# Reordering three instruction queues in the steady stages of a gated delta-rule and mixture-of-experts kernel

## The chip, the cores and the metric

The kernel runs on one core of one Trainium2 chip. The metric is the device time of one execution in microseconds (us). Engines are called as the profile calls them: PE (matrix multiplication), DVE (vector), ACT (activation), POOL (general purpose) and SP, which here issues nearly all DMA transfers. Each engine takes its own instructions strictly in the order in which the program wrote them, and semaphores tie the five orders together.

## The reference

One block of a model, in float32, on 4 sequences of 256 tokens of width 256. The input is layer-normalised, and then goes through two branches whose results are added to it:

```python
x = x + attn(xn) + ffn(xn)
# attn: 16 key heads, 32 value heads, each of 128
mixed = silu(causal_conv1d(xn @ w_qkv, conv_w))           # 4 taps
q, k, v = split(mixed); q, k = l2norm(q), l2norm(k)
core = gated_delta_rule(q, k, v, g, beta)                 # a recurrence over 256 tokens
core = core * rsqrt(mean(core**2) + eps) * norm_weight * silu(xn @ w_z)
attn = core @ w_out
# ffn: 8 experts, top 2 of them, and a shared expert of width 1024
```

The recurrence is `St = St*exp(g); St = St + k (v - k St)*beta; o = q St`. The kernel computes it in matrix form: for each head it forms decayed key-key and query-key products, inverts a unit triangular matrix, and multiplies.

## The kernel before

The first 217 us make the layer norm, the routing and the experts. After that come nineteen iterations, `b` from -2 to 16, one for each key head (each with its two value heads and four sequences) with work of three heads in flight at once. In iteration `b` the kernel projects and convolves for head `b + 2` and `b + 1`, makes the products of head `b + 1`, inverts and applies head `b`, and multiplies head `b - 1` by `w_out`.

The order within an iteration is written out by hand. A string of item names exists for PE, one for ACT, one for DVE; each engine's program runs through its string and emits the instructions of each item. `ORDER`, `ORDER_A` and `ORDER_V` serve iterations 1 to 12; five others (`OWN`) serve the iterations at either end. The items that the text speaks of:

- `P0` to `P7`: projection pieces. On PE six matmuls of 512 columns (lines 1422 to 1424), on ACT the first tap of the convolution (line 1140), on DVE the other three taps (line 1262); `S0` to `S7` on ACT is the SiLU behind each.
- `Z0` to `Z3`: the same on PE for the gate, with a SiLU on ACT.
- `D0` to `D3`: DVE scans of the decays (line 1271); `E0` to `E3`: ACT scales them (line 1194).
- `SQ`, `SO`: on PE sums of squares by a matrix of ones (lines 1484, 1582), on DVE what is made of them, of keys and of outputs.
- `K0` to `K3`: on PE the products of keys and queries for one sequence (lines 1492, 1494); on DVE four instructions write them, decayed, into the tile `nm` (line 1299). DVE `Ki` waits for PE `Ki` and for ACT `Ei`.
- `LA1`, `LA2`, `LB1`, `LB2`: four steps on PE that join inverted 32x32 blocks into the inverse (lines 1513 to 1546), each followed by a copy on ACT.
- `U1`, `U2`, `N21`, `VT`, `O`: apply the inverse (lines 1558, 1566, 1502, 1574).
- `OUT0` to `OUT7`: the output projection on PE (line 1591), two additions into `acc` on DVE (lines 1386, 1389).
- `W`: the next head's weights are split into two parts, on ACT (line 1132) and POOL (line 1069).

One path leaves these engines. Once all sixteen DVE instructions of `K0` to `K3` in iteration `b` have written `nm` for head `b + 1`, SP sends its 32x32 diagonal blocks to DRAM (line 991) and fetches them in another layout (line 998). POOL inverts them in 62 dependent steps and turns the result (lines 1089, 1092, 1095). SP then writes it to DRAM (lines 1006, 1009) and fetches it back in two layouts (lines 1015, 1019). The first of the fetched pieces is what `LA1` of iteration `b + 1` waits for (the semaphore `turned_inverse_blocks_in`), and further pieces serve `LA2` and the later steps.

PSUM is used in two rings: three banks for the projection pieces, five for everything else. An item waits for the user of its bank three or five places before it in PE's order, until ACT or DVE has read that one out. The order of PE thus also decides which item waits for which reader; the waits are worked out by the program from the three strings.

Of the kernel before, what the change touches and what calls it, by code (L numbers as in the profile page):

```python
# [58 lines left out]
def build(nc, x, w_heads, w_out, w_b, w_a, dt_bias, A_log, norm_w, router_w, w_up, w_down, out):  # L59
# [6 lines left out]
    with ExitStack() as ctx:  # L66
# [701 lines left out]
        with ExitStack() as c3:  # L768
# [65 lines left out]

            ORDER = ("P4 Z0 Z1 SO SQ K0 OUT0 K1 Z2 Z3 P5 P6 K2 K3 LA1 OUT1 OUT2 LA2 P7 OUT3 LB1 OUT4 OUT5 OUT6 LB2 P0 "
                     "P1 U1_0 U1_1 N21_0 N21_1 U2_0 VT0 VT1 U2_1 P2 P3 VT2 OUT7 O0 O1 O2 VT3 O3").split()
            ORDER_A = ("P4 SQ E0 Z0 E1 Z1 SO E2 Z2 Z3 SK P5 E3 LA1 W LA2 S4 P6 LB1 LB2 S5 P7 S6 U1_0 U1_1 P0 S7 P1 U2_0 "
                       "VT0 S0 VT1 P2 U2_1 S1 P3 S2 O0 VT2 O1 O2 S3 O3 VT3").split()  # L840
            ORDER_V = ("D0 D1 P4 SO SQ D2 K0 OUT0 K1 D3 K2 K3 P5 OUT1 OUT2 OUT3 P6 OUT4 OUT5 OUT6 P7 N21_0 N21_1 P0 P1 "
                       "P2 OUT7 P3 O0 O1 O2 O3").split()
            RING_A, RING_V = ("LA1", "LA2", "LB1", "LB2", "U1", "U2", "VT"), ("SQ", "N21", "O", "SO", "OUT", "DN")

            def kind(item):
                return item.split("_")[0] if "_" in item else (item if item in ("LA1", "LA2", "LB1", "LB2", "SQ", "SK", "SO", "W") else
                                                               item.rstrip("0123456789"))
# [14 lines left out]
                ),  # L862
                0: (
                    ("SQ K0 Z0 K1 Z1 LA1 K2 Z2 LA2 K3 Z3 LB1 P4 LB2 P5 U1_0 U1_1 P6 N21_0 N21_1 P7 U2_0 U2_1 P0 O0 P1 O1 "
                     "P2 VT0 P3 VT1 O2 VT2 VT3 O3").split(),
                    ("SQ Z0 Z1 LA1 Z2 LA2 Z3 LB1 W P4 LB2 P5 S4 U1_0 U1_1 SK P6 S5 U2_0 U2_1 P7 S6 P0 S7 O0 P1 S0 O1 "
                     "P2 S1 VT0 P3 S2 VT1 O2 VT2 S3 VT3 O3").split(),
                    ("SQ K0 K1 K2 K3 P4 MIX3 P5 N21_0 N21_1 P6 P7 P0 O0 P1 O1 P2 P3 O2 O3").split(),
                ),
                NG - 3: (  # L870
                    ("Z0 SO P4 Z1 SQ Z2 K0 OUT0 K1 OUT1 Z3 K2 P5 K3 P6 OUT2 P7 LA1 OUT3 LA2 OUT4 LB1 OUT5 LB2 P0 OUT6 "
                     "U1_0 U1_1 N21_0 P1 N21_1 U2_0 P2 U2_1 P3 VT0 OUT7 VT1 O0 O1 O2 O3 VT2 VT3").split(),
                    ("SQ Z0 E0 Z1 P4 Z2 E1 SO Z3 E2 E3 W P5 LA1 S4 LA2 P6 LB1 S5 LB2 P7 S6 U1_0 P0 U1_1 SK S7 P1 U2_0 S0 "
                     "P2 S1 U2_1 P3 VT0 VT1 S2 O0 O1 O2 O3 VT2 S3 VT3").split(),
# [24 lines left out]
            class Iteration:  # L899


                def __init__(self, b, behind):
                    def present(order):
                        return [i for i in order if kind(i) in LATER or not (b == -2 or b == -1 and i == "SQ") and (b <= NG - 3 and (b > -2 or i != "W") if i in EARLY else
                                                     -1 <= b <= NG - 2 if kind(i) in FRONT else
                                                     b >= 1 if kind(i) in TAIL else 0 <= b <= NG - 1)]

                    self.b, self.odd, self.behind = b, b % 2, behind
                    self.items_te, self.items_a, self.items_v = (present(order) for order in OWN.get(b, (ORDER, ORDER_A, ORDER_V)))
                    pieces, ring_a, ring_v = ([i for i in self.items_te if kind(i) in kinds] for kinds in (("P", "Z", "G", "H"), RING_A, RING_V))  # L910
# [731 lines left out]
```

## Time and profile before

| | us |
|---|---|
| median of 3 runs | 1067.32 (1067.28 to 1067.89) |
| the profiled execution | 1067.28 |
| its span, first to last instruction | 1065.3 |
| PE busy | 1012.8 (95%) |
| DVE busy | 803.1 (75%) |
| ACT busy | 640.1 (60%) |
| POOL busy | 523.1 (49%) |

Busy time is the sum over an engine's instructions; it says how full an engine is, not whether its idle time matters. From 423.5 to 912.3 us, ten iterations of the common order, PE is busy for 485.41 of 488.80 us and DVE for 444.97. In that stretch the kernel runs at one rhythm, and questions of order are questions of what each of its periods waits for.

### The profile page before, as it was taken

To read this page: it belongs to the slowest core of one execution; us is meant where nothing else is said; L and a number is where in the kernel's file an instruction comes from. 1 tells how busy PE (TensorE), PEld (TensorE's weight loads), DVE (VectorE), ACT (ScalarE), POOL (GpSimd) and SP (SyncE) were. 2 spreads that over 40 slices of the span, in tenths; PEclk is the share of its full clock that TensorE was granted. 3 is DMA by queue.
4 is the path that set the end of the run, shared out by engine and by line. 5 is a ranking of instruction groups with operands and counts; after the bars stand their busy time and mean duration, and the time that the engine had idled before them with its cause. 6 is when DMAs were issued, how large, how long until landed. Compare 5 with 4: busy or idle time off the path is not lost.

```text
span 1065.3 us, 22259 instructions
## 1 busy us (share of the span) xinstructions
PE 1012.8 (95%) x8190; PEld 780.8 (73%) x8190; DVE 803.1 (75%) x1469; ACT 640.1 (60%) x1176; POOL 523.1 (49%) x1140
## 2 busy tenths in 40 slices
PE   4979999999998999999999999999999999998997
PEld 3755666667785868788787878787887878685866
DVE  4473332267789898998989898989889898988644
ACT  4423222224587768677877767776767777675642
POOL 4500000178274647484755657474847465554620
PEclk8989999999999999999999999999999999998989
DMA  9943110151333332515143333335151523333121
GB/s 321 394 152 112 45 40 25 65 159 60 59 119 48 120 70 98 127 41 128 60 109 76 93 85 122 58 111 110 59 127 52 116 65 103 78 91 58 31 40 48
DMA packets 183513, 103.16 MB, mean 97 GB/s; under 512 B 155632, under 2 KB 169584, under 8 KB 180080
## 3 DMA queue, kind: packets, MB, share of 16 engines
q1 hardware_dynamic: 181872, 97.55, 33.7%
q0 software_dynamic: 1536, 4.20, 1.2%
q8 instruction: 67, 1.10, 0.4%
q14 instruction: 38, 0.31, 0.1%
HBM read 79.77 MB, written 21.95 MB: 95 GB/s over the span
## 4 chain that ended last, share of the span: by engine, by line
PE 61%; DVE 13%; ACT 3%; issue 2%; DVEq 0%; ACTq 0%
PE rg L1591 10%; PE pj L1422 7%; PE pj L1424 6%; PE pj L1423 6%; PE rg L1558 6%; PE rg L1574 5%; DVE nm L1299 4%; DVE shared_down_or_conv L1262 3%; PE rg L1492 3%; DVE hidden_or_decays L1271 3%; PE rg L1566 3%; PE rg L1575 2%; PE rg L1502 2%; PE rg L1537 2%; PE rg L1546 2%
## 5 line engine op out<-in xcount | busy, mean ns | idle before, releaser
L1262 DVE SCALAR_TENSOR_TENSOR shared_down_or_conv<-pj,taps,shared_down_or_conv 128x510 f32<-128x510 f32 x372 | 275.5, 744 | 43.2 <-ACT shared_down_or_conv L1140 29.2
L1089 POOL TENSOR_TENSOR rows<-rows,shared_down_or_conv 128x126 f32<-128x126 f32 (+22 forms) x496 | 188.9, 381 | 110.5 <-DMA shared_down_or_conv<-n_scratch 72.7
L1092 POOL TENSOR_TENSOR rows<-rows 128x126 f32<-128x126 f32 (+22 forms) x496 | 197.0, 397 | 38.9
L1422 PE MATMUL pj<-xhi,whi 128*128 128x512 f32 x376 | 160.6, 427 | 1.6 <-DVE shared_down_or_conv L1262 1.6
L1424 PE MATMUL pj<-xhi,wlo 128*128 128x512 f32 x376 | 149.3, 397 | 0.0
L1423 PE MATMUL pj<-xlo,whi 128*128 128x512 f32 x376 | 149.1, 397 | 0.0
L1299 DVE SCALAR_TENSOR_TENSOR nm<-rg,wneg,hidden_or_decays 128x512 f32<-128x512 f32 (+1 forms) x256 | 138.0, 607 | 7.3 <-PE rg L1494 6.7
L1591 PE MATMUL rg<-wo,gated 128*128 128x256 f32 x512 | 130.1, 392 | 0.1
L1069 POOL TENSOR_TENSOR wlo<-wraw,whi 128x1536 fp32r<-128x1536 f32 x15 | 52.2, 3482 | 111.4 <-ACT whi L1132 111.4
L1591 PEld LDWEIGHTS rg<-wo,gated 128*128 128x128 f32 x512 | 95.1, 193 | 15.1 <-issue 1.3
L1140 ACT ACTIVATE shared_down_or_conv<-pj,taps 128x512 f32<-128x512 f32 x124 | 85.9, 692 | 22.9 <-PE pj L1424 18.1
L1422 PEld LDWEIGHTS pj<-xhi,whi 128*128 128x128 f32 x376 | 71.0, 189 | 21.4 <-DVE shared_down_or_conv L1262 3.0
L1424 PEld LDWEIGHTS pj<-xhi,wlo 128*128 128x128 f32 x376 | 71.1, 189 | 17.1
L1271 DVE TENSOR_TENSOR_SCAN hidden_or_decays<-hidden_or_decays,start 128x256 f32<-128x256 f32 x120 | 81.6, 729 | 0.5
L1423 PEld LDWEIGHTS pj<-xlo,whi 128*128 128x128 f32 x376 | 71.4, 190 | 13.4
L328 POOL TENSOR_TENSOR late_lo<-late_raw_or_hidden,late_hi 128x2048 fp32r<-128x2048 f32 x1 | 4.5, 4509 | 150.9 <-ACT late_hi L401 150.9
L1386 DVE SCALAR_TENSOR_TENSOR acc<-rg,fr,acc 128x256 f32<-128x256 f32 x128 | 61.1, 477 | 22.2 <-PE rg L1591 21.6
L1574 PE MATMUL rg<-nm,zz 128*128 128x256 f32 x256 | 76.5, 381 | 0.7 <-ACT zz L1226 0.7
L1234 ACT ACTIVATE vn<-rg,ssk 128x128 f32<-128x128 f32 x256 | 72.3, 379 | 0.7 <-PE rg L1502 0.7
L1492 PE MATMUL rg<-kq 128*128 128x512 f32 x128 | 67.2, 607 | 4.5 <-DVE f L1373 1.8
L1558 PE MATMUL rg<-vn,rf 128*128 128x128 f32 x512 | 65.9, 278 | 0.3 <-ACT rf L1220 0.3
L1194 ACT ACTIVATE hidden_or_decays<-hidden_or_decays 128x128 f32<-128x128 f32 x120 | 42.2, 413 | 39.8 <-DVE hidden_or_decays L1271 39.7
(238 smaller groups left out, 1994.1 us busy)
## 6 DMA issues: line engine op xcount, KB each, us to landing
hidden_or_decays<-eg_scratch SPq DMA_DIRECT2D x16, 1536.0 KB, 8.2
wraw<-w_heads SPq DMA_DIRECT2D x16, 776.0 KB, 4.4
w1a<-w_up SPq DMA_DIRECT2D x9, 1024.0 KB, 7.6
shared_down_or_conv<-n_scratch SPq DMA_DIRECT2D x32, 256.0 KB
w2a<-w_down SPq DMA_DIRECT2D x8, 512.0 KB
wo<-w_out SPq DMA_DIRECT2D x16, 256.0 KB
n_scratch<-nm SPq DMA_DIRECT2D x64, 64.0 KB
rt_scratch<-shared_down_or_conv SPq DMA_DIRECT2D x32, 128.0 KB
```

What stands on the lines that cost most here:

```text
L1089: gp.tensor_tensor(tmp, rb[:, 0:r, t:t + 1].to_broadcast([P, r, w]), nb[:, t:t + 1, t + 1:].to_broadcast([P, r, w]), ALU.mult).then_inc(el ...
L1092: gp.tensor_tensor(rb[:, 0:r, t + 1:], rb[:, 0:r, t + 1:], tmp, ALU.add).then_inc(elim, 1)
L1262: v.scalar_tensor_tensor(out=y, in0=it.pbank[item][:, :, 0:S - s], scalar=taps[par][:, piece(j)[0], KS - 1 - s:KS - s], in1=y, op0=ALU.mul ...
L1271: v.tensor_tensor_scan(decay, decay, start[:, 0:S], 0.0, ALU.mult, ALU.add).then_inc(decay_made, 1)
L1299: v.scalar_tensor_tensor(out=nm[par][:, bh, lo:lo + 2 * w].rearrange("p (w s) -> p w s", w=2), in0=bank, scalar=wneg[:, 2 * b_ + c, r:r + ...
L1422: te.matmul(bank, whi[par][w], xhi[:, k, cols], start=(k == 0), stop=False)
L1423: te.matmul(bank, whi[par][w], xlo[:, k, cols], start=False, stop=False)
L1424: ins = te.matmul(bank, wlo[par][w], xhi[:, k, cols], start=False, stop=(k == KD - 1))
L1492: te.matmul(bank[:], kq[:, i, 1, 0:P], kq[:, i, :, :].rearrange("p w s -> p (w s)"), start=True, stop=True)
L1558: ins = te.matmul(bank[:, q * P:(q + 1) * P], rf[:, 2 * m + c, :], vn[:, c * BH + m, :], start=True, stop=True)
L1574: te.matmul(bank[:, r * S:(r + 1) * S], zz[:, s, :], nm[odd][:, s, 0:S], start=True, stop=False)
L1591: ins = te.matmul(bank[:, r * D:(r + 1) * D], gated[:, r, t * P:(t + 1) * P], wo[:, r, :], start=True, stop=True)
```

## The change

The three strings of iterations 1 to 12 are replaced. On PE, `SO` comes first; `Z2`, `P5`, `Z3` stand between `OUT0` and `K2`; `OUT1`, `OUT2` come before `LA1`, and `K3` comes behind it; the tail interleaves `O` and `VT` in another way. ACT and DVE follow: among others DVE now takes `P5`, `OUT1` and `OUT2` ahead of `K3`. In iteration 0 the tail changes on PE and ACT (`O3` ahead of the last transposes), and in iteration 13 `SO` and `Z0` change places on PE. No item is added, removed or altered.

```diff
-            ORDER = ("P4 Z0 Z1 SO SQ K0 OUT0 K1 Z2 Z3 P5 P6 K2 K3 LA1 OUT1 OUT2 LA2 P7 OUT3 LB1 OUT4 OUT5 OUT6 LB2 P0 "
...
+            ORDER = ("SO P4 Z0 SQ Z1 K0 K1 OUT0 Z2 P5 Z3 K2 OUT1 OUT2 P6 P7 LA1 K3 LA2 OUT3 OUT4 LB1 OUT5 LB2 P0 OUT6 "
+                     "U1_0 U1_1 N21_0 N21_1 P1 U2_0 P2 P3 U2_1 VT0 OUT7 O0 VT1 O1 O2 O3 VT2 VT3").split()
...
-            ORDER_V = ("D0 D1 P4 SO SQ D2 K0 OUT0 K1 D3 K2 K3 P5 OUT1 OUT2 OUT3 P6 OUT4 OUT5 OUT6 P7 N21_0 N21_1 P0 P1 "
...
+            ORDER_V = ("SO D0 D1 SQ P4 K0 D2 OUT0 K1 P5 OUT1 K2 D3 OUT2 K3 P6 OUT3 OUT4 OUT5 P7 OUT6 N21_0 P0 N21_1 P1 "
...
```

On PE, before, in iteration 3: the last rows of `P6`, then `K2`, `K3` and the head of `LA1`. `kq` holds keys and queries, `rg` is the ring of five banks; the names in brackets are the semaphores waited for.

```order
L1424 MATMUL pj<-xhi,wlo 128x512
L1492 MATMUL rg<-kq 128x512 [waits nm_made,kqv_made]
L1494 MATMUL rg<-kq 128x256 [waits nm_made]
L1492 MATMUL rg<-kq 128x512 [waits rv_emptied,kqv_made]
L1494 MATMUL rg<-kq 128x256 [waits nm_made]
L1513 MATMUL rg<-hidden_or_decays,nm 32x32 [waits nm_made,turned_inverse_blocks_in]
L1515 MATMUL rg<-p,nm 32x32
```

The same engine and iteration now: the end of `P7`, the head of `LA1`, and, after its other rows, its last one with `K3` and the head of `LA2`.

```order
L1424 MATMUL pj<-xhi,wlo 128x512
L1513 MATMUL rg<-hidden_or_decays,nm 32x32 [waits rv_emptied,turned_inverse_blocks_in,nm_made]
...
L1515 MATMUL rg<-p,nm 32x32
L1492 MATMUL rg<-kq 128x512 [waits nm_made,kqv_made]
L1494 MATMUL rg<-kq 128x256 [waits nm_made]
L1524 MATMUL rg<-rf,p 32x32 [waits rv_emptied,ra_emptied,odd_inverse_blocks_in]
```

`K3` has moved from in front of `LA1` to behind it.

On DVE, before: from `K1` to `K3` (a `K` is two rows of line 1299; line 1271 is `D3`) and the first row of `P5`.

```order
L1299 SCALAR_TENSOR_TENSOR nm<-rg,wneg,hidden_or_decays 128x512 x2
L1299 SCALAR_TENSOR_TENSOR nm<-rg,wneg,hidden_or_decays 128x256 x2
L1271 SCALAR_TENSOR_TENSOR hidden_or_decays<-hidden_or_decays,start 128x256 x2
L1299 SCALAR_TENSOR_TENSOR nm<-rg,wneg,hidden_or_decays 128x512 x2
L1299 SCALAR_TENSOR_TENSOR nm<-rg,wneg,hidden_or_decays 128x256 x2
L1299 SCALAR_TENSOR_TENSOR nm<-rg,wneg,hidden_or_decays 128x512 x2
L1299 SCALAR_TENSOR_TENSOR nm<-rg,wneg,hidden_or_decays 128x256 x2
```

Now: the end of `P5`, `OUT1`, `K2`, `D3`, `OUT2`, `K3` and the first row of `P6`.

```order
L1262 SCALAR_TENSOR_TENSOR shared_down_or_conv<-pj,taps,shared_down_or_conv 128x2x253
L1386 SCALAR_TENSOR_TENSOR acc<-rg,fr,acc 128x256
L1389 SCALAR_TENSOR_TENSOR acc<-rg,fr,acc 128x256
L1299 SCALAR_TENSOR_TENSOR nm<-rg,wneg,hidden_or_decays 128x512 x2
L1299 SCALAR_TENSOR_TENSOR nm<-rg,wneg,hidden_or_decays 128x256 x2
L1271 SCALAR_TENSOR_TENSOR hidden_or_decays<-hidden_or_decays,start 128x256 x2
L1386 SCALAR_TENSOR_TENSOR acc<-rg,fr,acc 128x256
L1389 SCALAR_TENSOR_TENSOR acc<-rg,fr,acc 128x256
L1299 SCALAR_TENSOR_TENSOR nm<-rg,wneg,hidden_or_decays 128x512 x2
L1299 SCALAR_TENSOR_TENSOR nm<-rg,wneg,hidden_or_decays 128x256 x2
L1262 SCALAR_TENSOR_TENSOR shared_down_or_conv<-pj,taps,shared_down_or_conv 128x2x255
```

`P5`, `OUT1` and `OUT2` have moved ahead of the last product `K3`.

## Rows read from the trace of the kernel before

**Rows 1.** Windows: start and end; length; busy us (and count) of each engine, PEclk
```profile
423.50:912.30 488.80, 485.41 (x4551) 387.38 (x4550) 444.97 (x787) 360.73 (x678) 297.41 (x679) 1.00 0.36 92
521.57:570.28 48.71, 48.71 (x458) 38.91 (x457) 44.70 (x80) 36.36 (x69) 29.41 (x68) 1.00 0.37 92
```

**Rows 2.** Waits of PE, 423 to 912 us: total, times, longest
```profile
PE rg L1513 <- DVE nm L1299: 2.9, 4, 1.6
```

**Rows 3.** Timeline of PE, iteration 5: start, length, instruction [idle before it]
```profile
524.81 1.03 PE L1591 MATMUL rg<-wo,gated 128*128 128x256 f32 x4
525.68 1.02 PE L1492 MATMUL rg<-kq 128*128 128x512 f32 x2
...
530.48 0.40 PE L1422 MATMUL pj<-xhi,whi 128*128 128x512 f32 x1
...
531.89 0.39 PE L1422 MATMUL pj<-xhi,whi 128*128 128x512 f32 x1
...
532.58 1.02 PE L1492 MATMUL rg<-kq 128*128 128x512 f32 x2
...
533.87 1.02 PE L1492 MATMUL rg<-kq 128*128 128x512 f32 x2
...
535.25 0.21 PE L1513 MATMUL rg<-hidden_or_decays,nm 32*32 32x32 f32 x1
...
536.38 1.99 PE L1591 MATMUL rg<-wo,gated 128*128 128x256 f32 x8
```

**Rows 4.** Timeline of PE, first row of `LA1` in iterations 2, 6, 12, 13
```profile
388.48 0.18 PE L1513 MATMUL rg<-hidden_or_decays,nm 32*32 32x32 f32 x1 [0.50 <-DVE nm L1299]
...
583.97 0.21 PE L1513 MATMUL rg<-hidden_or_decays,nm 32*32 32x32 f32 x1
...
880.08 0.18 PE L1513 MATMUL rg<-hidden_or_decays,nm 32*32 32x32 f32 x1 [1.57 <-DVE nm L1299]
...
934.15 0.21 PE L1513 MATMUL rg<-hidden_or_decays,nm 32*32 32x32 f32 x1
```

**Rows 5.** Timeline of DVE, rows that end with `K3`, iterations 1, 5, 11
```profile
338.34 4.27 DVE L1299 SCALAR_TENSOR_TENSOR nm<-rg,wneg,hidden_or_decays 128x512 f32<-128x512 f32 x8
...
534.08 4.29 DVE L1299 SCALAR_TENSOR_TENSOR nm<-rg,wneg,hidden_or_decays 128x512 f32<-128x512 f32 x8
...
829.88 2.96 DVE L1299 SCALAR_TENSOR_TENSOR nm<-rg,wneg,hidden_or_decays 128x256 f32<-128x256 f32 x6
```

**Rows 6.** Timeline of SP: blocks out; last transfer that `LA1` needs, iterations 6, 12
```profile
538.39 2.91 SPq L991 DMA_DIRECT2D n_scratch<-nm  x4
...
580.93 0.73 SPq L1015 DMA_DIRECT2D p<-rt_scratch  x1
...
876.71 0.77 SPq L1015 DMA_DIRECT2D p<-rt_scratch  x1
```

**Rows 7.** Timeline of POOL: first step and closing copy of one inversion
```profile
547.34 0.24 POOL L1089 TENSOR_TENSOR rows<-rows,shared_down_or_conv 128x31 f32<-128x31 f32 x1 [4.33 <-DMA shared_down_or_conv<-n_scratch]
...
576.37 1.14 POOL L1095 COPY shared_down_or_conv<-rows 128x512 f32<-128x512 f32 x1
```

**Rows 8.** Timeline of PE, first `K0` of all
```profile
217.38 1.10 PE L1492 MATMUL rg<-kq 128*128 128x512 f32 x2 [1.25 <-PEq L237]
```

**Rows 9.** Timeline of DVE, the `K0` that belongs to it
```profile
219.00 2.19 DVE L1299 SCALAR_TENSOR_TENSOR nm<-rg,wneg,hidden_or_decays 128x512 f32<-128x512 f32 x4 [2.42 <-PE rg L1494]
```

**Rows 10.** The page, costliest groups: busy, mean ns of one, idle before
```profile
L1262 DVE SCALAR_TENSOR_TENSOR shared_down_or_conv<-pj,taps,shared_down_or_conv 128x510 f32<-128x510 f32 x372 | 275.5, 744 | 43.2 <-ACT shared_down_or_conv L1140 29.2
L1386 DVE SCALAR_TENSOR_TENSOR acc<-rg,fr,acc 128x256 f32<-128x256 f32 x128 | 61.1, 477 | 22.2 <-PE rg L1591 21.6
```

**Rows 11.** Timeline of DVE, end of iteration 0
```profile
321.83 0.75 DVE L1364 SCALAR_TENSOR_TENSOR gated<-rg,nwneg,zs 128x512 f32<-128x512 f32 x1 [2.32 <-ACT sq L1244]
```

**Rows 12.** Timeline of PE, `LA1` of iteration 14
```profile
979.72 0.23 PE L1513 MATMUL rg<-hidden_or_decays,nm 32*32 32x32 f32 x1 [3.92 <-DVE nm L1299]
```

**Rows 13.** Windows around it, columns as in rows 1
```profile
878.50:885.00 6.50, 4.93 (x172) 4.30 (x172) 6.39 (x13) 2.57 (x4) 1.62 (x1) 1.00 0.75 103
979.80:986.30 6.50, 5.83 (x73) 4.87 (x74) 2.54 (x5) 1.84 (x3) 0.00 (x0) 0.50 0.59 84
```

More of the change, by code:

```diff
@@ L832, in build @@
             FIRST_ROWS = 12
-            ORDER = ("P4 Z0 Z1 SO SQ K0 OUT0 K1 Z2 Z3 P5 P6 K2 K3 LA1 OUT1 OUT2 LA2 P7 OUT3 LB1 OUT4 OUT5 OUT6 LB2 P0 "
-                     "P1 U1_0 U1_1 N21_0 N21_1 U2_0 VT0 VT1 U2_1 P2 P3 VT2 OUT7 O0 O1 O2 VT3 O3").split()
-            ORDER_A = ("P4 SQ E0 Z0 E1 Z1 SO E2 Z2 Z3 SK P5 E3 LA1 W LA2 S4 P6 LB1 LB2 S5 P7 S6 U1_0 U1_1 P0 S7 P1 U2_0 "
-                       "VT0 S0 VT1 P2 U2_1 S1 P3 S2 O0 VT2 O1 O2 S3 O3 VT3").split()
-            ORDER_V = ("D0 D1 P4 SO SQ D2 K0 OUT0 K1 D3 K2 K3 P5 OUT1 OUT2 OUT3 P6 OUT4 OUT5 OUT6 P7 N21_0 N21_1 P0 P1 "
+            ORDER = ("SO P4 Z0 SQ Z1 K0 K1 OUT0 Z2 P5 Z3 K2 OUT1 OUT2 P6 P7 LA1 K3 LA2 OUT3 OUT4 LB1 OUT5 LB2 P0 OUT6 "
+                     "U1_0 U1_1 N21_0 N21_1 P1 U2_0 P2 P3 U2_1 VT0 OUT7 O0 VT1 O1 O2 O3 VT2 VT3").split()
+            ORDER_A = ("SQ SO P4 E0 Z0 E1 Z1 P5 E2 Z2 W SK S4 LA1 E3 P6 LA2 Z3 S5 LB1 P7 S6 LB2 U1_0 P0 U1_1 S7 P1 S0 P2 "
+                       "U2_0 U2_1 S1 P3 O0 VT0 O1 VT1 S2 O2 O3 VT2 S3 VT3").split()
+            ORDER_V = ("SO D0 D1 SQ P4 K0 D2 OUT0 K1 P5 OUT1 K2 D3 OUT2 K3 P6 OUT3 OUT4 OUT5 P7 OUT6 N21_0 P0 N21_1 P1 "
                        "P2 OUT7 P3 O0 O1 O2 O3").split()
@@ L864, in build @@
                     ("SQ K0 Z0 K1 Z1 LA1 K2 Z2 LA2 K3 Z3 LB1 P4 LB2 P5 U1_0 U1_1 P6 N21_0 N21_1 P7 U2_0 U2_1 P0 O0 P1 O1 "
-                     "P2 VT0 P3 VT1 O2 VT2 VT3 O3").split(),
-                    ("SQ Z0 Z1 LA1 Z2 LA2 Z3 LB1 W P4 LB2 P5 S4 U1_0 U1_1 SK P6 S5 U2_0 U2_1 P7 S6 P0 S7 O0 P1 S0 O1 "
-                     "P2 S1 VT0 P3 S2 VT1 O2 VT2 S3 VT3 O3").split(),
+                     "VT0 P2 VT1 P3 O2 O3 VT2 VT3").split(),
+                    ("SQ Z0 Z1 LA1 Z2 LA2 Z3 LB1 W P4 LB2 P5 S4 U1_0 U1_1 SK P6 S5 U2_0 U2_1 P7 S6 P0 S7 O0 P1 S0 O1 VT0 "
+                     "P2 S1 VT1 P3 S2 O2 O3 VT2 S3 VT3").split(),
                     ("SQ K0 K1 K2 K3 P4 MIX3 P5 N21_0 N21_1 P6 P7 P0 O0 P1 O1 P2 P3 O2 O3").split(),
@@ L870, in build @@
                 NG - 3: (
-                    ("Z0 SO P4 Z1 SQ Z2 K0 OUT0 K1 OUT1 Z3 K2 P5 K3 P6 OUT2 P7 LA1 OUT3 LA2 OUT4 LB1 OUT5 LB2 P0 OUT6 "
+                    ("SO Z0 P4 Z1 SQ Z2 K0 OUT0 K1 OUT1 Z3 K2 P5 K3 P6 OUT2 P7 LA1 OUT3 LA2 OUT4 LB1 OUT5 LB2 P0 OUT6 "
                      "U1_0 U1_1 N21_0 P1 N21_1 U2_0 P2 U2_1 P3 VT0 OUT7 VT1 O0 O1 O2 O3 VT2 VT3").split(),
```

## The prediction, before the result was known

> **What bounds the kernel now.** I read the windows first, to see how full each engine is where the changed order rules, then PE's waits, then the timelines around the one item that waits. In the ten iterations from 423.5 to 912.3 us PE is busy 485.41 of 488.80 us, and in iteration 5 for all of its 48.71 us; DVE is busy 44.70 of those [rows 1]. So PE's queue is the bound: about 48.7 us an iteration, whatever its order, unless it waits. It waits at one item only, `LA1`, for 2.9 us in ten iterations [rows 2]. The profile names the DVE line 1299 as releaser, but `LA1` waits for several semaphores at once, and line 1299 had long passed the writes whose bank it needs. The last to come was the landing of the line-1015 transfer.
>
> That transfer ends the path through DRAM and POOL. For the passage from iteration 5 to 6, `K3` ends on DVE at 534.08 + 4.29 = 538.37 [rows 5]; SP starts at once, at 538.39 [rows 6]. POOL's first step comes at 547.34, after a wait for the fetched blocks, and its copy ends at 576.37 + 1.14 = 577.51 [rows 7]. SP has issued the last transfer that `LA1` needs by 580.93 + 0.73 = 581.66 [rows 6], and `LA1` runs at 583.97 [rows 4]. The legs are 9.0 + 30.1 + 4.2 + 2.3 = 45.6 us. Nothing of an iteration's other work stands in them.
>
> How long must this path be? From the end of `K3` to the end of that issue I find 42.9 to 44.6 us over eleven passages (iterations 1 to 12), mean 43.8; the passage above has 43.3 and the last one 877.48 - 832.84 = 44.6 [rows 5, 6]. From there to `LA1` it took 2.1 to 2.6 us in the six passages in which `LA1` really waited, mean 2.4; the last is 880.08 - 877.48 = 2.6 [rows 4, 6]. Together 46.2 us, between 45.0 and 47.2. The time available is 45.6 in the passage shown, so the path is just about as long as the schedule allows. `LA1` to `LA1` over ten iterations is (880.08 - 388.48) / 10 = 49.16 us [rows 4], against PE's 48.71: 0.45 us an iteration is all that better order could win back from it.
>
> **The change part by part.** Only order moves, so the sums of busy time stay. What matters is where `K3` and `LA1` now stand.
>
> *The new loop.* Before, PE issued `K3` ahead of `LA1`, so a late `LA1` did not delay the `K3` of the same iteration. Now `K3` is queued behind it. `LA1` of iteration b cannot run before the inverse blocks land; `K3` of b cannot run before `LA1` of b; the blocks for iteration b + 1 cannot leave before DVE has done `K3` of b. That is a closed loop, once round per iteration, and no iteration can be shorter than it. Its length: `LA1` holds PE for 536.38 - 535.25 = 1.13 us [rows 3]. From the start of a `K` on PE to the start of its DVE part it takes 219.00 - 217.38 = 1.62 us where DVE was waiting for it [rows 8, 9], and the DVE part takes 2.19 [rows 9]. So 4.94 us from `LA1` to the end of `K3`, then 46.2 us of path: 51.1 us per iteration, against 49.16 now. That is 1.97 us more for each of the ten steps from `LA1` of iteration 2 to that of iteration 12: +19.7 us.
>
> *DVE's queue ahead of `K3`.* It gains `P5` (3 x 0.744) and `OUT1` and `OUT2` (4 x about 0.477), 4.1 us in all [rows 10]. On PE `LA1` itself comes later within the iteration by one piece (531.89 - 530.48 = 1.41) and two `OUT` (525.68 - 524.81 = 0.87 each), and earlier by one `K` (533.87 - 532.58 = 1.29) [rows 3]: +1.86. Had PE not been put into the loop at all, DVE alone would take 4.1 - 1.86 = 2.3 us from a path with no slack. The two effects do not add: both make the end of `K3` late against `LA1`. Counting positions from before, where `K3` ended 538.37 - 535.25 = 3.1 us after `LA1` started, DVE would end it 5.4 us after; but with iterations of 51.1 us DVE has 51.1 - 44.7 = 6.4 us of idle time and catches up, and then PE's 4.94 decides. I take 4.94 and keep 5.4 for the range (+0.4 x 10 = +4 us).
>
> *Entry.* In iteration 0 `O3` moves ahead of the last transposes on PE and ACT. DVE waited 2.32 us for that square [rows 11], and I take the whole of it as gained. DVE then reaches the end of `K3` in iteration 1 at 342.61 - 2.3 + 4.1 = 344.4, and `LA1` of iteration 2 comes 46.2 later at 390.6, against 388.48 [rows 4, 5]: +2.1. If nothing is gained it is +4.4.
>
> *Exit.* Iteration 13 keeps its order but for `SO` and `Z0`, with `K3` ahead of `LA1`. From `LA1` of 12 to that of 13 took 934.15 - 880.08 = 54.07 us [rows 4]. The path needs 4.94 + 46.2 = 51.1, so PE's queue decides there, and it is shorter by the 1.86 that now stand ahead of `LA1` in iteration 12, less some 0.3 of new waits: -1.5. Behind it nothing changes.
>
> *New small waits.* `SO` now follows `O3` with two transposes between them and needs the ACT square of `O3`; `LB2` follows `LB1` with one `OUT` between instead of three, and needs ACT's copy. I put about 0.1 and 0.6 us on them, an estimate from the spacing of these items; in iterations of the common order PE has 51.1 - 48.7 = 2.4 us to hide them in, ahead of `LA1`'s release. Without that cover they would cost 0.7 x 11 = 8 us. The move of `W` on ACT ahead of `LA1`, and of `E3` and `P6` ahead of the copies of `LA2`, end in the same slack: `E3` follows the copy of `LA1` and is done before PE's `K3`, if narrowly.
>
> The sum: 19.7 + 2.1 - 1.5 = +20.3. The profiled execution took 1067.28 (a span of 1065.3 and 2.0 around it), the median of the runs is 1067.32: **1087.6 us**.
>
> **A rival from the clock.** PE would stand idle up to 51.1 - 48.7 = 2.4 us at each `LA1`, about 1.7 after the small waits. The granted clock of the stretch behind the 1.57 us wait at 880.08 stayed at 1.00; behind the 3.92 us wait at 979.72 it was 0.50 for the next 6.5 us, which is 1.2 of 2.4 GHz [rows 4, 12, 13]. So the new wait lies between a wait that kept the clock and one that lost it. If the clock fell each time, `LA1` and the PE part of `K3` would take twice as long, 1.13 + 1.62 us more at most, on the loop: 53.9 an iteration, +27 us over the forecast, **1115 us**. The Trainium skill (TensorE: Matmul & The Clock Gate, section on what is actually happening) says the gate is set by how busy the array has recently been, so that a wait can slow the work behind it; by that rule this rival is the outcome if 1.7 us of idle time counts as not busy, and the trace agrees in kind at 979.72, not at 880.08.
>
> **The other rivals.** *The loop does not bind.* If the path through DRAM and POOL were shorter at its new place in the iteration, by 2 us or more, PE's queue would decide again. Then the waits at `LA1` go (10 x 0.45 = 4.5) and the exit gives 1.5: **1061 us**, faster. For it: the nine microseconds before POOL's first step are mostly transfers, and they move some 4 us to where other transfers may be fewer. Against it: the inversion's 30.1 us have no transfer in them, and none of eleven passages came under 45.0. *Half of it.* With every passage as short as the shortest, 45.0, the iteration is 49.9: +7.8 in place of 19.7, +0.9 at the entry and -1.5 at the exit, **1074 us**. *No change*: the loop at just 49.2 us, needing a path of 44.2, so below the shortest: 1067.
>
> The other side of the forecast has the longest passages: 47.2 gives 52.1 an iteration, +29.8, +3.1 and -1.5: 1099 us; with DVE at 5.4 it is 1103.
>
> **How the numbers follow.** A few runs of this kernel tell a difference from none at about 0.2%, here 2.1 us. The loop as computed, 1078 to 1098: 0.66. Half of it, about 1074: 0.10. The clock rival, or longer for another reason, beyond 1098: 0.13. The loop does not bind, 1061: 0.07. No change: 0.04. Faster is thus 0.07, same 0.04, slower 0.89. The likeliest time is 1087.6, and the range from 1074 to 1102 leaves out the two cases at and below no change (0.11) and most of the clock rival (about 0.09).
>
> **What would show it.** In the changed profile: `LA1` starts 51.1 us apart from iteration 2 to 12, with PE idle 1 to 2.5 us before it in nearly every one; PE's waits put tens of microseconds, not 2.9, on line 1513; DVE's `K3` ends 4.9 us after `LA1` starts, and `LA1` follows 46 us after that. POOL's inversion still takes 30 us. The granted clock stays at 1.00 from 423 to 950 us. The forecast is wrong if `LA1` comes without idle time before it, or if the waits sit on other lines, such as `SO` (1582) or `LB2` (1546), by more than 1 us an iteration; a path of under 44.5 us would refute its main term, and a clock of 0.50 inside the common iterations would name the clock rival.

## The result, and the profile after

| | before | after |
|---|---|---|
| median of the timed runs, us | 1067.3 | 1083.8 (1083.0 to 1088.4) |
| ratio to before | | 1.0168, 95% interval 1.0135 to 1.0200 |
| the profiled execution, its span | 1067.28, 1065.3 | 1077.03, 1075.2 |
| `LA1` to `LA1`, iterations 2 to 12 | 49.16 | 51.03 |

The change makes the kernel slower by 16.5 us; 20.3 had been forecast. The profiled execution of the changed kernel is only 9.75 us longer than that of before. That is an accident of the part in front of the heads, which the change doesn't touch: its first `K0` starts at 209.46 us, against 217.38 [rows 8]; the first `K0` of the twelve versions run later starts at 217.2 to 219.5, so the early one is the exception. The whole distance is there already at one product on DVE (line 537), 57.43 - 49.56 = 7.87 us; before, then after:

```profile
57.43 0.69 DVE L537 TENSOR_TENSOR hidden_or_decays<-pu,sg 128x512 f32<-128x512 f32 x1 [7.05 <-remote]
49.56 0.69 DVE L537 TENSOR_TENSOR hidden_or_decays<-pu,sg 128x512 f32<-128x512 f32 x1 [2.11 <-PE pu L655]
```

In before DVE stood idle for 7.05 us there, for a cause that the profile doesn't name, and PE later for 6.52 us up to 74.01. In that idle time PE's granted clock fell to 0.50, from 71.7 to 78.4 us; in after the same stretch of the program has 1.00. The delay was thus there before the clock fell, and the clock isn't what made the 8 us. Windows (start and end; length; busy us and count of PE, PEld, DVE, ACT, POOL; PEclk, DMA share, GB/s), before:

```profile
71.70:78.40 6.70, 4.39 (x12) 3.61 (x13) 5.26 (x9) 2.58 (x5) 0.00 (x0) 0.50 0.00 0
```

and after, that stretch and then the ten iterations of the common order:

```profile
63.80:70.50 6.70, 6.09 (x30) 4.98 (x30) 5.75 (x10) 2.78 (x5) 0.00 (x0) 1.00 0.47 157
410.60:920.90 510.30, 496.13 (x4564) 390.99 (x4563) 448.60 (x791) 359.34 (x682) 297.95 (x680) 1.00 0.35 88
```

I therefore count from the first `K0`, and there the two traces differ by the amount that the medians show: 1075.2 - 209.5 = 865.7 us to the end of the span, against 1065.3 - 217.4 = 847.9, so +17.8. PE is now busy 496.13 of 510.30 us, where it was 485.41 of 488.80 [rows 1]. That is 14 us without work instead of 3.4, and also 11 us more of busy time for nearly as many instructions (4564 against 4551), so some of them last longer. Line 1422, for one, now takes 436 ns on average, against 427; that small stalls of the new order are counted in here is my reading, not shown. The timeline of PE shows the distance between iterations: the first rows of `LA1` of iterations 2, 6, 7 and 12, and the `K3` behind it in iteration 6.

```profile
380.87 0.21 PE L1513 MATMUL rg<-hidden_or_decays,nm 32*32 32x32 f32 x1
...
584.30 0.18 PE L1513 MATMUL rg<-hidden_or_decays,nm 32*32 32x32 f32 x1 [1.02 <-DVE nm L1299]
...
585.43 1.13 PE L1492 MATMUL rg<-kq 128*128 128x512 f32 x2
...
634.80 0.18 PE L1513 MATMUL rg<-hidden_or_decays,nm 32*32 32x32 f32 x1 [0.29 <-DVE nm L1299]
...
891.16 0.18 PE L1513 MATMUL rg<-hidden_or_decays,nm 32*32 32x32 f32 x1 [1.76 <-issue]
```

(891.16 - 380.87) / 10 = 51.03 us an iteration, against 49.16 [rows 4]. Of the +17.8, 18.7 lie there; 0.3 lie ahead of it, from the first `K0` to `LA1` of iteration 2; -0.9 between `LA1` of 12 and of 13, and -0.3 behind.

One passage of the path, from iteration 6 to 7, on DVE (`K3`), SP, POOL and SP again:

```profile
587.03 2.19 DVE L1299 SCALAR_TENSOR_TENSOR nm<-rg,wneg,hidden_or_decays 128x512 f32<-128x512 f32 x4 [1.00 <-PE rg L1494]
...
589.25 1.95 SPq L991 DMA_DIRECT2D n_scratch<-nm  x4
592.68 1.13 SPq L998 DMA_DIRECT2D shared_down_or_conv<-n_scratch  x2
...
598.31 0.24 POOL L1089 TENSOR_TENSOR rows<-rows,shared_down_or_conv 128x31 f32<-128x31 f32 x1 [13.66 <-DMA shared_down_or_conv<-n_scratch]
...
627.21 1.14 POOL L1095 COPY shared_down_or_conv<-rows 128x512 f32<-128x512 f32 x1
...
631.78 0.83 SPq L1015 DMA_DIRECT2D p<-rt_scratch  x1
```

Read as a chain: `LA1` starts at 584.30; PE's `K3` stands behind it at 585.43; DVE waited 1.00 us for that and ends `K3` at 589.22, 4.92 us after `LA1` started. SP takes it up at 589.25, POOL at 598.31; its copy ends at 628.35; SP has issued the last piece by 632.61, and `LA1` runs at 634.80, 45.6 us after the end of `K3`. POOL is idle for 13.66 us before its first step: it waits for the loop too, and is not what is full. The sum 4.92 + 45.6 is the 50.5 between these two `LA1`. It is so in any order, whatever PE waits for, since the two parts are cut at the same points; that the loop sets the pace has to come from the experiments.

PE's waits from 423 to 930 us (total, times, longest), where before had only one entry worth naming [rows 2]:

```profile
PE rg L1513 <- DVE nm L1299: 3.8, 5, 1.2
PE rg L1546 <- issue: 3.2, 10, 0.3
PE rg L1484 <- ACT sqk L1188: 2.7, 9, 0.3
PE rg L1513 <- issue: 2.0, 2, 1.8
```

`LA1` accounts for 3.8 + 2.0 = 5.8 us here, not for the 18.7 that the iterations grew by. The growth must therefore be mostly somewhere else in PE's queue, and the experiments had to say whether the loop or that queue sets the 51.03.

### The profile page after: what moved, and what is told of

It is laid out like the page before. It is cut to its first block, busy times and chain, and to the rows that moved or that the text cites. A ratio compares the mean times of both kernels' runs of the same rounds, so it can differ in the third digit from the quotient of the medians.

```text
span 1075.2 us, 22259 instructions
## 1 busy us (share of the span) xinstructions
PE 1018.8 (95%) x8190; PEld 781.0 (73%) x8190; DVE 803.7 (75%) x1469; ACT 634.6 (59%) x1176; POOL 522.2 (49%) x1140
## 4 chain that ended last, share of the span: by engine, by line
PE 54%; DVE 12%; ACT 7%; issue 4%; POOL 2%; DMA 1%; SPq 0%; DVEq 0%; ACTq 0%
PE rg L1591 8%; PE pj L1422 5%; PE rg L1558 5%; PE rg L1574 5%; PE pj L1424 5%; PE pj L1423 5%; DVE nm L1299 4%; DVE shared_down_or_conv L1262 4%; PE rg L1492 3%; PE rg L1566 3%; ACT vn L1234 3%; PE rg L1575 2%; ACT sqk L1188 2%; PE rg L1537 2%; PE rg L1494 2%
## 5 line engine op out<-in xcount | busy, mean ns | idle before, releaser
L1422 PE MATMUL pj<-xhi,whi 128*128 128x512 f32 x376 | 163.9, 436 | 0.9 <-DVE shared_down_or_conv L1262 0.9
L1386 DVE SCALAR_TENSOR_TENSOR acc<-rg,fr,acc 128x256 f32<-128x256 f32 x128 | 61.0, 477 | 25.2 <-PE rg L1591 24.7
L1558 PEld LDWEIGHTS rg<-vn,rf 128*128 128x128 f32 x512 | 63.8, 191 | 4.0 <-ACT rf L1220 0.7
L1364 DVE SCALAR_TENSOR_TENSOR gated<-rg,nwneg,zs 128x512 f32<-128x512 f32 x64 | 46.4, 746 | 26.3 <-ACT sq L1244 18.5
L1389 DVE SCALAR_TENSOR_TENSOR acc<-rg,fr,acc 128x256 f32<-128x256 f32 x128 | 62.0, 484 | 4.5
```

What stands on the lines that cost most here:

```text
L1422: te.matmul(bank, whi[par][w], xhi[:, k, cols], start=(k == 0), stop=False)
L1558: ins = te.matmul(bank[:, q * P:(q + 1) * P], rf[:, 2 * m + c, :], vn[:, c * BH + m, :], start=True, stop=True)
```

## The experiments

In all of them I took three numbers from the trace: the mean distance of `LA1` from iteration 2 to 12 (the period); how long the path from the end of `K3` to the next `LA1` was; and PE's own queue. For the last I took, for each pair of neighbouring items in PE's order, the shortest distance between their starts over the common iterations, and added these up: an iteration in which no item waits longer than it must. It gave 48.68 us for before, as the full iteration of [rows 1] has it, and 50.06 for after. What the mean distances have above these lies almost wholly ahead of `LA1` and between `LA2` and the item behind it, the two items that wait for blocks of the inverse: 0.33 and 0.12 us an iteration in before, 0.63 and 0.25 in after. The kernel before stood at 1067.8 to 1068.9 in these comparisons.

### Closing the loop alone

The one exchange on PE in before that makes the loop:

```diff
-P5 P6 K2 K3 LA1 OUT1
+P5 P6 K2 LA1 K3 OUT1
```

> The kernel before with one item moved on PE alone: K3 from directly ahead of LA1 to directly behind it. Theory loop (LA1, K3 on PE, K3 on DVE, transfers and inversion, LA1 of the next iteration close a loop of 4.9 + 46.0 us): LA1 to LA1 becomes 51 us, about +1.8 for each of ten to eleven iterations, 1083 to 1088 us. Theory queue (the changed kernel is slower because PE's own queue, without any wait for the inverse, grew from 48.7 to 50.1 us through the new places of SO, SQ, LB2 and K3): this kernel keeps those places but for K3, and should come at 1067 to 1070 us.

Measured: 1093.5 us against 1067.9, ratio 1.0217 (1.0159 to 1.0275), period 51.23. Waits of PE from 390 to 903 us, and its first and last `LA1` there:

```profile
PE rg L1513 <- DVE nm L1299: 19.9, 11, 2.9
```

```profile
390.72 0.18 PE L1513 MATMUL rg<-hidden_or_decays,nm 32*32 32x32 f32 x1 [1.94 <-DVE nm L1299]
...
902.99 0.18 PE L1513 MATMUL rg<-hidden_or_decays,nm 32*32 32x32 f32 x1 [1.48 <-DVE nm L1299]
```

This is the picture that I had forecast for the change: every `LA1` waits, 1.8 us on average. The one exchange costs more than the whole change, and more than the 1083 to 1088 expected for the loop. With PE idle that long the granted clock fell four times, behind the `LA1` at 390.7, 645.3, 697.1 and 800.2 us; two of the four windows, columns as above:

```profile
698.40:701.70 3.30, 3.30 (x7) 1.89 (x7) 0.67 (x1) 1.88 (x2) 1.34 (x1) 0.50 0.24 37
800.80:804.20 3.40, 3.40 (x44) 2.21 (x38) 0.00 (x0) 1.97 (x2) 0.30 (x1) 0.50 0.42 57
```

So the rival from the clock is real, for this kernel: a stretch of 3.3 to 3.4 us at 1.2 of 2.4 GHz behind four of eleven `LA1`, and none at all in the common iterations of the change. In these four iterations `K3` ended 5.6 to 6.5 us after `LA1` started instead of 4.92, 5.1 us in all, on the loop. That is close to the 5.5 us by which e1 went beyond its upper end of 1088.

### The same exchange with a short path

If the loop is what costs, the exchange must be free once the path has slack. I cut the inversion to 21 of its 31 steps, which leaves the inverse incomplete, first in before (no exchange), then together with the exchange.

```diff
-NELIM = 2 * (C32 - 1) + 4
+NELIM = 2 * 21 + 4
...
-for t in range(C32 - 1):
+for t in range(21):
```

> The kernel before with the same 21 of 31 elimination steps (the inverse is left incomplete). Both theories: the waits at LA1 and LA2, 0.37 us an iteration by the trace, go, and PE's queue of 48.7 us decides: 1062 to 1064 us. The distance between this kernel and the changed one with the same cut is what the order costs PE's own queue: 10 to 11 times 1.38 us, 13 to 15 us, by theory queue and by theory loop alike.

> The kernel before with K3 behind LA1 on PE and with 21 of the 31 elimination steps (the inverse is left incomplete). Theory loop: with some 9 us taken from the loop it is 42 us long and binds nothing; what stays is the 0.2 us that K3's new place costs PE's queue, so the same as the kernel before with that cut, 1056 to 1060 us, although the same move costs 25 us with the whole inversion. If the move itself costs something else (a bank, the granted clock), the time stays 10 us or more above 1057.

Measured: 1056.7 (ratio 0.9884, 0.9842 to 0.9925) and 1056.1 (0.9886, 0.9854 to 0.9919), both with a period of 48.71 us. Window of e4 from `LA1` of 2 to that of 12:

```profile
387.50:874.50 487.00, 487.00 (x4561) 388.98 (x4560) 446.88 (x791) 363.49 (x680) 216.03 (x480) 1.00 0.36 92
```

PE is busy for all of the 487.00 us. The exchange that costs 25.6 us with the full inversion costs nothing, -0.6, with the short one: the loop is shown, and with it that PE's queue of before is 48.7 us. e4 gained more than expected, 11 us and not 4 to 6. Its profiled execution, against that of before, puts 4.5 of it in these ten iterations, as computed from [rows 1, 4]; 2.0 ahead of them; and 4.8 behind them, where the `LA1` of iteration 14 no longer waits its 3.9 us [rows 12]. I had read that wait and not counted it as something that the path owns.

### The change with a short path

The same cut of the inversion in the changed kernel.

> The changed kernel with 21 of the 31 elimination steps of POOL (the inverse is left incomplete), some 6 us off the path. Theory loop: the period falls from 51.0 to PE's own 50.1 and no further, 1073 to 1077 us, with no idle time before LA1 or LA2. Theory queue: the waits at LA1 and LA2 are 0.75 us an iteration and would go too, but if the growth of PE's queue is the whole loss, the time falls only by what the waits are above those of before (0.4 an iteration), to 1078 to 1081.

Measured: 1072.5 us, ratio 1.0043 (1.0023 to 1.0063), period 50.15. Against after, its profiled execution has 8.8 us less in the ten iterations and 3.9 less behind them. PE's waits, 423 to 912 us:

```profile
PE rg L1546 <- issue: 3.2, 10, 0.3
PE rg L1484 <- ACT sqk L1188: 2.9, 10, 0.3
```

No `LA1` waits. The loop is gone, and yet an iteration takes 50.15 us, where before's order with the same cut takes 48.71. In the medians the two differ by 15.8 us. This is the second thing in the change: a longer queue on PE, by 1.4 us an iteration, whatever the path does. It refuted my "about 48.7 us an iteration, whatever its order".

### The two halves of the change, each with the full and the short path

The new strings differ from the old in a middle (`K0` to `P1`: what is done about `K3` and `LA1`) and in the ends (`SO`, `SQ`, the tail of `O` and `VT`). Before with the new ends:

```diff
-P4 Z0 Z1 SO SQ K0 OUT0 K1
+SO P4 Z0 SQ Z1 K0 OUT0 K1
...
-U2_0 VT0 VT1 U2_1 P2 P3 VT2 OUT7 O0 O1 O2 VT3 O3
+U2_0 P2 P3 U2_1 VT0 OUT7 O0 VT1 O1 O2 O3 VT2 VT3
```

and before with the new middle:

```diff
-K0 OUT0 K1 Z2 Z3 P5 P6 K2 K3 LA1 OUT1 OUT2 LA2 P7 OUT3 LB1 OUT4 OUT5 OUT6 LB2 P0 P1 U1_0 U1_1 N21_0 N21_1 U2_0
+K0 K1 OUT0 Z2 P5 Z3 K2 OUT1 OUT2 P6 P7 LA1 K3 LA2 OUT3 OUT4 LB1 OUT5 LB2 P0 OUT6 U1_0 U1_1 N21_0 N21_1 P1 U2_0
```

with ACT and DVE to match.

> The kernel before with only the two ends of the changed order: SO first with SQ behind Z0, and the tail P2 P3 U2_1 VT0 OUT7 O0 VT1 O1 O2 O3 VT2 VT3, on all three engines; the middle, with K3 ahead of LA1 and P5 behind K3 on DVE, stays as before. PE's own queue should grow by about half of the 1.4 us, to 49.1 to 49.4 us an iteration (SO and SQ apart, and a wait for the squares of the keys). By theory loop this is the small part of the loss, 1068 to 1074 us; by theory queue with the ends as its main cause, 1078 or more.

> The kernel before with only the middle of the changed order (from K0 to P1, with K3 behind LA1 and P5, OUT1, OUT2 ahead of DVE's K3); both ends as before. Earlier runs had each of two things alone at the full size of the loss: K3's place (51.2 us an iteration) and the two ends (50.5). If they are two limits of which the longer counts, this kernel has the loop's 51.0 and comes at 1083 to 1092 us. If their costs add up, it lacks the ends' share and comes at 1072 or less.

> The same middle with 21 of the 31 elimination steps (the inverse is left incomplete), so that the loop binds nothing. What is left is PE's queue. If the ends make its growth, this one is at 48.9 to 49.2 us an iteration (K3 behind LA1 0.2, the wait at LB2 0.3), 1058 to 1062 us. If the middle makes it, it stays near 50.1 and 1072 us, where the changed kernel was with the same cut.

> The two ends alone with 21 of the 31 elimination steps (the inverse is left incomplete). The ends alone had no wait at LA1 and cost 17 us. If that is PE's own queue and the reader of its banks, shortening the inversion changes nothing in the common iterations: 50.5 us each, and the time falls only by what the cut gives at iterations 14 and 15 (4 to 7 us), 1077 to 1081 us. If the inverse was behind it after all, 1060.

Measured, medians in us and the period behind each:

| order | full inversion | cut inversion |
|---|---|---|
| before | 1067.8, 49.16 | 1056.7, 48.71 |
| new ends (e7, e12) | 1084.6, 50.51 | 1081.3, 50.51 |
| new middle (e10, e11) | 1094.7, 52.09 | 1063.7, 49.25 |
| both, the change (after, e3) | 1083.8, 51.03 | 1072.5, 50.15 |

The ratios of the four runs to before are 1.0143 (1.011 to 1.0175), 1.0110 (1.0078 to 1.0142), 1.0220 (1.0186 to 1.0254) and 0.9952 (0.9929 to 0.9975). The last row of the table is no sum of the two above it. The new middle is slow mainly with the full inversion: that is the loop, with 0.5 us an iteration of queue. The new ends are slow either way: that is PE's queue. Three of the four medians lay just above what was expected of them: e10 at 1094.7 against 1083 to 1092, e11 at 1063.7 against 1058 to 1062, e12 at 1081.3 against 1077 to 1081. The change has both, and the period is about the longer of the two limits, not their sum: a longer queue on PE fills time that it would have stood idle ahead of `LA1`.

PE's waits in e7, 394 to 900 us, and one `P3`:

```profile
PE pj L1422 <- DVE shared_down_or_conv L1262: 5.5, 10, 0.6
PE rg L1484 <- ACT sqk L1188: 3.0, 10, 0.3
```

```profile
516.71 0.50 PE L1422 MATMUL pj<-xhi,whi 128*128 128x512 f32 x1 [0.56 <-DVE shared_down_or_conv L1262]
```

No wait at `LA1`; 0.56 us at each `P3`, for DVE to read out the bank of an earlier piece, and 0.30 at each `SQ`. These are 0.85 of the 1.80 us by which the queue grew from 48.71; the rest is spread in steps too small for a wait to be shown. But the wait at `P3` belongs to this mixture of old and new and not to the change: in after and in e3 line 1422 is not among the waits, and from `P2` to `P3` the shortest distance is 1.48 us as in before, against 2.19 here. (In the new middle DVE takes `P0` ahead of `N21_1`, in e7 still behind it.) Without these 0.7 us the new ends are worth about 1.1 us an iteration. I had forecast 1068 to 1074 for e7, which was the same error as in the prediction: the ends were taken as free.

In e10 the loop shows as it does in e1; waits from 394 to 915 us, one `LA1`, and the window behind it:

```profile
PE rg L1513 <- DVE nm L1299: 7.2, 5, 2.0
PE rg L1513 <- issue: 6.9, 3, 2.4
PE rg L1546 <- issue: 3.2, 10, 0.3
```

```profile
446.89 0.18 PE L1513 MATMUL rg<-hidden_or_decays,nm 32*32 32x32 f32 x1 [2.01 <-DVE nm L1299]
```

```profile
446.90:457.10 10.20, 10.20 (x172) 7.21 (x172) 6.29 (x12) 4.61 (x9) 0.14 (x2) 0.50 0.41 59
```

For 10.2 us after that wait the granted clock was 0.50, and the same after 552.8; after 395.8 and 709.8 it was so for 3.4 us. The median of e10 is the slowest of all. (Its profiled execution, 1101.4, is also the longest of its five runs, so the period of 52.09 is on the high side.)

### Opening the loop again

In the change, `K3` and `OUT2` exchanged on PE and on DVE, so that `K3` is back ahead of `LA1`:

```diff
-K2 OUT1 OUT2 P6 P7 LA1 K3 LA2
+K2 OUT1 K3 P6 P7 LA1 OUT2 LA2
...
-D3 OUT2 K3 P6
+D3 K3 OUT2 P6
```

> The changed kernel with K3 and OUT2 exchanged on PE and on DVE, so that K3 is ahead of LA1 again and OUT2 fills the place between LA1 and LA2. Theory loop: the loop is open, what is left is PE's own queue of 50.1 us, so 0.9 us less for each of ten iterations than in the changed kernel: 1073 to 1077 us, with LA1 to LA1 at 50.1 to 50.3. Theory queue: K3 has no part in it, 1082 to 1085. A third possibility, that DVE's longer queue ahead of K3 (P5, OUT1) keeps the path late all the same, would show as idle time before LA1 and 51 us.

Measured: 1093.8 us, ratio 1.0248 (1.0200 to 1.0296), period 51.29. Both theories missed, since both held that the loop would be open. It was not. (The third possibility on record, a late path and 51 us, had the period, but not what makes the path late, nor the place of the idle time.) DVE's waits (385 to 903 us), its row of `K3` in one iteration, and the two rows of ACT that it waits for:

```profile
DVE nm L1299 <- ACT hidden_or_decays L1194: 14.9, 10, 3.3
```

```profile
545.27 2.19 DVE L1299 SCALAR_TENSOR_TENSOR nm<-rg,wneg,hidden_or_decays 128x512 f32<-128x512 f32 x4 [1.55 <-ACT hidden_or_decays L1194]
```

```profile
542.75 0.18 PE L1513 MATMUL rg<-hidden_or_decays,nm 32*32 32x32 f32 x1 [0.24 <-DVE nm L1299]
...
543.99 0.61 ACT L1203 COPY p<-rg 128x512 f32<-128x512 f32 x1 [2.51 <-PE rg L1515]
544.48 0.69 ACT L1194 ACTIVATE hidden_or_decays<-hidden_or_decays 128x128 f32<-128x128 f32 x2
```

`LA1` runs on PE at 542.75, its copy on ACT stands next, behind that `E3` (line 1194), and DVE's `K3` needs `E3`: it ends at 547.46, 4.7 us after `LA1` started, as in the change (4.9). The string of ACT closes the same loop by itself: it has `LA1 E3`, where before had `E3 LA1`. So the change closes the loop twice, on PE and on ACT. The version has a second cost, which comes of the same late `K3`: on PE `OUT3` now waits for DVE to read out the bank of `K3`, and the shortest distances add up to 50.77 us, against 50.06 in the change. PE's waits, 423 to 912 us:

```profile
PE rg L1591 <- DVE nm L1299: 4.2, 6, 1.0
```

The trace explains only a part of the median, too: its execution, 1085.2 us, was the fastest of four, the others took 1093.7 to 1098.7, and what these had more is not known. A version with `E3` ahead of `LA1` too was not run, so it stays open what the new order would be worth with both strands opened; the column of the cut inversion puts it at no less than some 1 us an iteration behind before.

### Is there something to win on the other side

If the path bounds before by 0.45 us an iteration, then an earlier `K3` should win it. `OUT0` moved from in front of `K1` to behind `K3`, on PE and DVE:

```diff
-SQ K0 OUT0 K1 Z2 Z3 P5 P6 K2 K3 LA1
+SQ K0 K1 Z2 Z3 P5 P6 K2 K3 OUT0 LA1
```

> The kernel before with OUT0 moved behind K3 on PE (directly ahead of LA1, which so keeps its place) and on DVE. K3 then ends some 1.2 us earlier against LA1 (OUT0 is 0.95 us and a reciprocal of 0.24 on DVE). Theory path (what LA1 waits for is the end of K3 plus 46 us): the 0.37 us of waits an iteration at LA1 and LA2 mostly go, 1063 to 1065 us, 3 to 4 less than before. Theory queue: PE's own queue is the same, no difference beyond the 0.4 us an iteration of either theory, and the same time if what LA1 waits for is not set by K3: 1067.

Measured: 1068.0, ratio 1.0000 (0.9981 to 1.0019), where 1063 to 1065 was expected. `K3` did end 0.9 us earlier against `LA1` (2.04 us after it instead of 2.94), and the waits at `LA1` fell from 2.9 to 1.3 us. The period stayed at 49.13. Waits of PE, 423 to 912 us:

```profile
PE rg L1513 <- DVE nm L1299: 1.3, 3, 0.8
PE pj L1422 <- ACT zs L1167: 0.6, 2, 0.4
```

What `LA1` gave back, other waits partly took. By the distances between starts the period is 0.46 us above PE's 48.67: about 0.18 ahead of `LA1`, where before had 0.33, 0.11 behind `LA2` and 0.13 behind `P5` and `P6`. The path grew as well: from the end of `K3` to the next `LA1` it took 47.1 us on average, against 46.2 in before.

The other candidate is the new tail of iteration 0, where `O3` stands ahead of the last transposes. Alone, and together with the move of `OUT0` (the string of PE; ACT's is changed to match):

```diff
-P2 VT0 P3 VT1 O2 VT2 VT3 O3
+VT0 P2 VT1 P3 O2 O3 VT2 VT3
```

> The kernel before with the new tail of iteration 0 alone. Together with OUT0's move it seemed to give 2 us, with LA1 of iteration 1 2.6 us earlier against the first K0. If DVE's late start into iteration 1 is what that iteration waits for, 1064.5 to 1066.5 us against a before of 1067.5; if the 46 us from K3 of iteration 0 decide, no difference.

> The kernel before with OUT0 behind K3, and the new tail of iteration 0 (O3 ahead of the last transposes on PE and ACT), which is part of the change. The second edit takes a wait of 2.3 us from DVE at the end of iteration 0; in the changed kernel LA1 of iteration 1 came 0.45 us earlier against the first K0. Expected: 0.5 to 2 us below the kernel with OUT0 alone, 1061 to 1064 us, if DVE is what iteration 1 waits for; no difference between the two if PE is.

Measured: 1066.7 against 1068.9, ratio 0.9975 (0.9957 to 0.9993); and 1066.0, ratio 0.9986 (0.9963 to 1.0009). The first is the one version with the whole inversion that came out faster than before, by 0.25%; for the second 1061 to 1064 had been expected. In e6 the first `K0` and `LA1` of iteration 1:

```profile
218.27 1.10 PE L1492 MATMUL rg<-kq 128*128 128x512 f32 x2 [1.25 <-PEq L237]
...
337.67 0.18 PE L1513 MATMUL rg<-hidden_or_decays,nm 32*32 32x32 f32 x1 [0.59 <-DVE nm L1299]
```

They are 119.4 us apart, against 121.8 in before: the 2.3 us that the prediction took as gained in iteration 0 are gained. So part of the change is worth having by itself.

## Why the prediction came out, point by point

The time (1087.6, measured 1083.8), the sign and the range held, and so did the loop as the main cause. What missed was the length of PE's queue, the entry term, the signs in the profile, and the price of one rival.

- **The path, 46.2 us.** Right: 46.02 on average over the eleven passages of after, from 45.2 to 47.05. The inversion with its copy takes 30.2 us as before, and the stretch of transfers ahead of POOL's first step hardly shrank in its new place, 9.0 us on average against 9.3.
- **`LA1` to the end of `K3`, 4.94 us.** Right: 4.92 in nine of the ten iterations from 2 to 11, 5.07 in the other. DVE did catch up, as argued; the 5.4 of the wider range did not come.
- **The period, 51.1 us, +19.7 in ten.** 51.03 and +18.7. e1 and e8 show the mechanism: 25.6 us with the path full, nothing with it short. In the change itself the loop is worth less than the forecast had it, 0.9 us an iteration (51.03 against 50.15 in e3), because PE's queue had grown beneath it.
- **Entry, +2.1.** Mis-sized: +0.3. `K3` of iteration 1 ended 0.9 us later, counted from the first `K0`, where I had 1.8, and the path behind it took 45.3 us, at the short end of its spread. I had taken DVE's queue as what decides in that iteration; `K3` ended 5.03 us after `LA1` of iteration 1, so it was PE.
- **Exit, -1.5.** It was -0.9, and behind it -0.3 more.
- **"About 48.7 us an iteration, whatever its order."** Wrong. The work is the same, but the shortest distances between items add up to 50.06 us in after. The small waits were put at 0.7 us; with what does not show as a wait PE's queue grew by 1.4 us. By items, the pieces of the two ends need about 1.1 us more, the middle 0.3. Three of them can be seen in after: `SQ` waits for ACT's squares of the keys, `LB2` starts after 0.32 us of idle time behind the one `OUT` that now parts it from `LB1`, and an `O` matmul that would have started some 0.2 us earlier does so only when ACT has read out the bank of `VT0`, at 557.84 + 1.13 = 558.97:

```profile
557.84 1.13 ACT L1234 ACTIVATE vn<-rg,ssk 128x128 f32<-128x128 f32 x4
...
565.01 1.98 ACT L1188 ACTIVATE sqk<-kq 128x2048 f32<-128x2048 f32 x1
```

```profile
558.67 0.38 PE L1575 MATMUL rg<-nm,zz 128*128 128x128 f32 x2
559.11 0.67 PE L1574 MATMUL rg<-nm,zz 128*128 128x256 f32 x2
...
567.14 1.07 PE L1484 MATMUL rg<-sqk,ones 128*32 128x512 f32 x8 [0.30 <-ACT sqk L1188]
...
592.55 0.35 PE L1546 MATMUL rg<-rf,zz 64*64 64x64 f32 x5 [0.32 <-issue]
```

- **What hid the miss.** The longer queue cost almost nothing here, since the loop at 51.1 was longer still: it ate the idle time ahead of `LA1`. That is why the time came out close and the picture did not. I had written that PE would be idle 1 to 2.5 us before nearly every `LA1` and that tens of microseconds would be put on line 1513; it is idle for more than 0.3 us before five of ten, and the waits are 5.8 us. Someone who had checked the forecast by these signs alone would have refuted it, and been wrong on the mechanism. That the time came so close is in part luck: where the forecast picture did appear, in e1, the clock fell too, and the time was 1093.5.
- **The clock rival.** It didn't come in after: 1.00 throughout the common iterations. The longer queue left less idle time; that this is the reason is likely and not shown. In e1 and e10, with before's ends, it did, in part; they are 10 us slower than the change. The Trainium skill (TensorE: Matmul & The Clock Gate, section on what is actually happening) sets the gate by how busy the array has been recently, and e1 and e10 agree in kind: the spells at 0.50 stand behind idle time at `LA1`. The wait ahead of it does not by itself decide, though: in e1 the clock stayed at 1.00 behind waits of 1.93, 2.14 and 2.31 us, and fell behind 1.29, 1.94, 2.16 and 2.89. The price was right in kind: 0.7 to 1.6 us on the loop each time in e1, where the prediction had 2.75 at most, but in four iterations and not in all.
- **The rival "the loop does not bind", 1061.** Its condition didn't hold, and its price was wrong too. e3 makes that condition true and measures 1072.5; of its gain 3.9 us lie behind the ten iterations, which this rival did not claim: so about 1076, not 1061. By the table a new order without its loop is slower than before, because of its ends.

What stays open: why the queue of the ends takes some 0.6 us an iteration more than its visible waits; what the slower executions of e2 had; and the version with both strands of the loop opened.

## What to carry to other kernels

When an item moves behind a wait in an engine's string, ask whether the work that ends this wait in the next iteration starts from that item. If so the order closes a loop, its length is a lower bound of the period, and it has to be looked for in the string of every engine that the item passes, since opening it on one alone, as in e2, won nothing. Of several limits on a period the longest counts: cut each by itself before they are added, and expect that a second defect can hide in the slack of the first. The length of an in-order engine's queue is no constant of its work either; with few banks, the neighbours of an item decide whose read-out it waits for.

## What the runs showed of the hardware

The cost of idle time on PE was more than the idle time. In e10 one wait of 2.01 us was followed by 10.2 us at a granted clock of 0.50, and another of the same length by 3.4 us; in e1 four waits were followed by 3.3 to 3.4 us each, while the seven others at `LA1`, of 0.9 to 2.3 us, were not. A spell of 0.50 can also be the trace of a delay and not its source: the one from 71.7 to 78.4 us in before, absent in after, looks like the cause of the 8 us between the two executions, and the delay was there 14 us before it. Two profiled executions could for that reason not be compared by their spans.
